# Turning an attention kernel's z by DMA instead of TensorE, and masking its maximum pass on VectorE

### What is the reference?

```python
# resid 2 x 2048 x 256, 16 heads of 64, float32 everywhere
q, k, v = (einsum('bsd,dhk->bshk', resid, W) for W in (W_Q, W_K, W_V))
scores = einsum('bqhc,bshc->bhqs', q, k) / sqrt(64)
scores = where(triu(ones, k=1), -1e6, scores)          # causal
z = einsum('bhqs,bshc->bqhc', softmax(scores), v)
x = layernorm(resid + einsum('bqhc,chd->bqd', z, W_out) + b_out)
# then a feed-forward layer, 256 -> 1024 -> 256, on dequantized weights, added to x, and a layernorm
```

### What was edited?

The turns of z leave TensorE and the lanes. ScalarE now copies `z_pair` out of SBUF as a 16-bit high part, GpSimd subtracts for the low part, and one DMA for each unit and query block turns both parts into `z_T`. The matmul that added the mask to a diagonal chunk is gone; on such a chunk VectorE adds a mask held in SBUF and takes the maximum in one instruction, which also writes the masked scores back to PSUM. In a row of v the column of ones stands behind the high part, a column of zeros follows, and the low part starts at an even place. The order table is another one.

```diff
--- before.py
+++ after.py
@@ -36,9 +36,9 @@
 NQ = S // QB
 NBLK = 2 * NQ
 TPB = QB // P
-VW = 2 * C + 1
-VS = VW + 1
 VZ = C + 1
+V_LO = C + 2
+VS = V_LO + C
 START = 1
 LAG = 3
 NP = 5
@@ -95,27 +95,27 @@
 AHEAD_SLOTS, AHEAD_GROUPS, AHEAD_CHUNKS, AHEAD_TURNS = 2, 6, 12, 2
 
 PATTERN = """
-cccccsppsstcppos
-ccscsscps
...
-gsppppppposscs
-z
+cccscspcsptcs
+cpposscscccs
...
+pgpppspspppss
+oz
 """.split()
 MAXES = 4
 Z_BANKS = 1
@@ -228,7 +228,7 @@
 
 
 RING_AT = places(("chunk", "turn", "values", "group", "peaks", "scales"))
-LANE_AT = places(("scores", "out"))
+LANE_AT = places(("scores",))
 
 
 def peaks_before(at):
@@ -251,7 +251,7 @@
             return ctx.enter_context(nc.semaphore(name))
 
         ident_b = sb("ident_b", [P, P], BF16)
-        mask_q = sb("mask_q", [P, P], BF16)
+        mask_q = sb("mask_q", [P, QB], BF16)
         mask_k = sb("mask_k", [P, P], BF16)
         row_sel = sb("row_sel", [TPB, TPB, P], F16)
         ones = sb("ones", [32, P])
@@ -273,8 +273,8 @@
         row_max = sb("row_max", [P, MAXES, TPB, NQ])
         neg_max = sb("neg_max", [P, 2, TPB])
         z_rcp = sb("z_rcp", [P, 2, TPB])
-        z_pair = sb("z_pair", [P, 2, TPB, 2, C])
-        z_full = sb("z_full", [P, QB])
+        z_pair = sb("z_pair", [P, 2, TPB, 2 * C])
+        z_parts = sb("z_parts", [P, 2, 2, TPB, 2 * C], F16)
         wo_raw = shared[0][:, 0:PAIRS * D].rearrange("p (g d) -> p g d", g=PAIRS)
         wo_parts = shared[1][:, :].bitcast(F16).rearrange("p (a g d) -> p a g d", a=2, g=PAIRS)
         wo_full = shared[0][:, PAIRS * D:2 * PAIRS * D].rearrange("p (g d) -> p g d", g=PAIRS)
@@ -313,7 +313,8 @@
         probs_split = sem("probs_split")
         slot_used = sem("slot_used")
         rcp_ready = sem("rcp_ready")
-        z_done, z_split = sem("z_done"), sem("z_split")
+        z_done, z_hi_done, z_split = sem("z_done"), sem("z_hi_done"), sem("z_split")
+        z_turned = [sem(f"z_turned{q}") for q in range(NQ)]
         wo_loaded, wo_hi_done = sem("wo_loaded"), sem("wo_hi_done")
         block = ctx.enter_context(nc.Block())
 
@@ -378,6 +379,15 @@
                 sp.wait_ge(x_split_late, NQ)
                 sp.dma_start(wo_raw, wout).then_inc(wo_loaded, 16)
 
+            def turn_outputs(m, q):
+
+                reach(sp, z_stored, 16 * m)
+                sp.sem_inc(passed, 1)
+                sp.wait_ge(z_split, m * NQ + q + 1)
+                sp.sem_inc(passed, 1)
+                sp.dma_start_transpose(z_T[:, q, :, :].rearrange("p a (t c) -> p (a t) c", t=TPB),
+                                       z_parts[:, q % 2, :, :, :].rearrange("p a t c -> p (a t c)")).then_inc(z_turned[q], 16)
+
             def store(m):
 
                 if m == UNITS - 1:
@@ -386,8 +396,9 @@
                     sp.wait_ge(z_stored, 16 * PAIRS)
                     sp.dma_start(shared[0][:, :].bitcast(F16).rearrange("p (g t) -> p g t", g=PAIRS),
                                  zT_dram[0].rearrange("p g a t -> p g (a t)")).then_inc(early_in, 16)
-                sp.wait_ge(z_split, NQ * m + NQ)
-                sp.sem_inc(passed, 1)
+                for q in range(NQ):
+                    sp.wait_ge(z_turned[q], 16 * m + 16)
+                    sp.sem_inc(passed, 1)
                 b, p = m // PAIRS, m % PAIRS
                 sp.dma_start(zT_dram[b * NQ:b * NQ + NQ, :, p:p + 1, :, :].rearrange("q p g a t -> p q (g a t)"),
                              z_T[:, :, :, :].rearrange("p q a t -> p q (a t)")).then_inc(z_stored, 16)
@@ -401,6 +412,8 @@
                     copy_group(m, *x)
                 if what == "load_wo":
                     load_wo(m)
+                if what == "out":
+                    turn_outputs(m, *x)
                 if what == "store":
                     store(m)
         @block.gpsimd
@@ -411,14 +424,14 @@
             nc.gpsimd.memset(mask_k[:, :], 0.0).then_inc(consts, 1)
             nc.gpsimd.memset(row_sel[:, :, :], 0.0).then_inc(consts, 1)
             nc.gpsimd.memset(ones[:, :], 1.0).then_inc(consts, 1)
-            nc.gpsimd.memset(v[:, :, :, :, 0:1], 1.0).then_inc(consts, 1)
-            nc.gpsimd.memset(v[:, :, :, :, VW:VS], 0.0).then_inc(consts, 1)
+            nc.gpsimd.memset(v[:, :, :, :, C:VZ], 1.0).then_inc(consts, 1)
+            nc.gpsimd.memset(v[:, :, :, :, VZ:V_LO], 0.0).then_inc(consts, 1)
             pool.wait_ge(consts, 8)
             for m in (ident, ident_b):
                 nc.gpsimd.affine_select(out=m[:, :], in_=m[:, :], compare_op=ALU.not_equal, fill=1.0, base=0,
                                         pattern=[[-1, P]], channel_multiplier=1).then_inc(consts, 1)
 
-            nc.gpsimd.affine_select(out=mask_q[:, :], in_=mask_q[:, :], compare_op=ALU.is_ge, fill=NEG, base=0,
+            nc.gpsimd.affine_select(out=mask_q[:, QB - P:QB], in_=mask_q[:, QB - P:QB], compare_op=ALU.is_ge, fill=NEG, base=0,
                                     pattern=[[-1, P]], channel_multiplier=1).then_inc(consts, 1)
             nc.gpsimd.affine_select(out=mask_k[:, :], in_=mask_k[:, :], compare_op=ALU.is_ge, fill=NEG, base=0,
                                     pattern=[[1, P]], channel_multiplier=-1).then_inc(consts, 1)
@@ -444,8 +457,9 @@
 
             def low_z(m, q):
 
-                pool.wait_ge(lane_read, LANE_AT[("out", m, q)] + 1)
-                nc.gpsimd.tensor_tensor(z_T[:, q, 1, :], z_full[:, :], z_T[:, q, 0, :], ALU.subtract).then_inc(z_split, 1)
+                pool.wait_ge(z_hi_done, m * NQ + q + 1)
+                nc.gpsimd.tensor_tensor(z_parts[:, q % 2, 1, :, :], z_pair[:, q % 2, :, :], z_parts[:, q % 2, 0, :, :],
+                                        ALU.subtract).then_inc(z_split, 1)
 
             def low_wo(u):
 
@@ -531,14 +545,11 @@
                 nc.scalar.activation(p_full[:, at % NP, to], lane_bank(a)[:, P * f:QB], ACT.Exp,
                                      scale=1.0 / SCORE).then_inc(lane_read, 1)
 
-            def out_rows(m, q):
-
-                a = LANE_AT[("out", m, q)]
-                reach(act, z_stored, 16 * m)
-                reach(act, z_split, NQ * m + q)
-                act.wait_ge(lane_ready, a + 1)
-                nc.scalar.activation(z_T[:, q, 0, :], lane_bank(a), ACT.Copy)
-                nc.scalar.activation(z_full[:, :], lane_bank(a), ACT.Copy).then_inc(lane_read, 1)
+            def high_z(m, q):
+
+                reach(act, z_turned[(q + 2) % NQ], 16 * (m + q // 2))
+                act.wait_ge(z_done, m * NBLK + 2 * q + 2)
+                nc.scalar.activation(z_parts[:, q % 2, 0, :, :], z_pair[:, q % 2, :, :], ACT.Copy).then_inc(z_hi_done, 1)
 
             def split_wo(u):
 
@@ -558,7 +569,7 @@
                 if what == "scores":
                     probs(m, *x)
                 if what == "out":
-                    out_rows(m, *x)
+                    high_z(m, *x)
                 if what == "wo":
                     split_wo(*x)
 
@@ -571,15 +582,20 @@
 
                 t = slice(TPB * u, TPB * u + TPB)
                 full = bank_of(r).rearrange("p (t h c) -> p t h c", t=TPB, h=2)
-                nc.vector.tensor_copy(v[:, m % 2, t, :, 1:1 + C], full).then_inc(v_hi_ready, 1)
+                nc.vector.tensor_copy(v[:, m % 2, t, :, 0:C], full).then_inc(v_hi_ready, 1)
                 dve.wait_ge(v_hi_ready, m * NQ + u + 1)
-                nc.vector.tensor_tensor(v[:, m % 2, t, :, 1 + C:1 + 2 * C], full, v[:, m % 2, t, :, 1:1 + C],
+                nc.vector.tensor_tensor(v[:, m % 2, t, :, V_LO:VS], full, v[:, m % 2, t, :, 0:C],
                                         ALU.subtract).then_inc(ring_read, 1)
 
             def chunk(r, m, n, t, c):
 
-                nc.vector.reduce_max(row_max[:, n % MAXES, t, c:c + 1], bank_of(r)[:, 0:chunk_width(n, t, c)],
-                                     AX.X).then_inc(ring_read, 1)
+                w = chunk_width(n, t, c)
+                bank, most = bank_of(r)[:, 0:w], row_max[:, n % MAXES, t, c:c + 1]
+                if c == block_of(n)[1]:
+                    nc.vector.tensor_tensor_reduce(out=bank, in0=bank, in1=mask_q[:, QB - w:QB], scale=1.0, scalar=NEG,
+                                                   op0=ALU.add, op1=ALU.max, accum_out=most).then_inc(ring_read, 1)
+                else:
+                    nc.vector.reduce_max(most, bank, AX.X).then_inc(ring_read, 1)
                 if ("chunk", n, t, c) == chunks_of(n)[-1]:
 
                     dve.wait_ge(ring_read, r + 1)
@@ -619,12 +635,10 @@
                 at = m * NBLK + n
                 dve.wait_ge(slot_used, m * NSLOT + SLOTN[n] + 1)
                 z = z_bank(at)
-                nc.vector.reciprocal(z_rcp[:, at % 2, :], z[:, :, 0]).then_inc(rcp_ready, 1)
+                nc.vector.reciprocal(z_rcp[:, at % 2, :], z[:, :, C]).then_inc(rcp_ready, 1)
                 dve.wait_ge(rcp_ready, at + 1)
-                last_turned = m * NQ + q - 2
-                if last_turned >= 0:
```

(48 more changed lines are left out.)

### What does the profiler show before the change?

How to read it: one execution, slowest core, us unless ns; L and a number is a source line. 1 busy time by engine, 2 the same in 40 slices (tenths; PEclk the granted TensorE clock), 3 DMA queues, 4 the chain that set the end, 5 groups by cost and what they waited for, 6 DMA issues and landing times. The chain is left out here.

```text
span 1865.5 us, 54744 instructions
## 1 busy us (share of the span) xinstructions
PE 1767.3 (95%) x22604; PEld 1275.7 (68%) x22604; DVE 1357.0 (73%) x2652; ACT 1545.1 (83%) x3221; POOL 1357.5 (73%) x806
## 2 busy tenths in 40 slices
PE   3799999999999999999999999999999997899997
PEld 2466676767676767666766676667676665789886
DVE  5977777777777787878787877777777763656563
ACT  2599999999999999999999999999999992455464
POOL 3387878787988888878787879797979893333232
PEclk8899999999999999999999999999999998999998
DMA  3003010101010101010101010101010206231200
GB/s 121 15 8 87 8 41 8 42 6 41 6 39 10 39 11 38 11 61 11 43 9 42 8 42 8 41 8 42 8 41 8 69 20 221 83 120 69 91 12 23
DMA packets 45623, 75.09 MB, mean 40 GB/s; under 512 B 5568, under 2 KB 32448, under 8 KB 44224
## 3 DMA queue, kind: packets, MB, share of 16 engines
q1 hardware_dynamic: 45376, 71.59, 12.2%
HBM read 33.82 MB, written 20.97 MB: 29 GB/s over the span
## 5 line engine op out<-in xcount | busy, mean ns | idle before, releaser
L442 POOL TENSOR_TENSOR p_lo<-p_full,p_hi 128x1024 f16<-128x1024 f32 (+1 forms) x640 | 1162.9, 1840 | 209.6 <-ACT p_full L531 205.6
L581 DVE TENSOR_REDUCE row_max<-psum 128x1 f32<-128x512 f32 (+3 forms) x1280 | 714.8, 603 | 130.5 <-PE psum L793 78.7
L530 ACT ACTIVATE p_hi<-psum 128x512 f16<-128x512 f32 (+3 forms) x1280 | 716.2, 560 | 92.5 <-PE psum L831 59.1
L531 ACT ACTIVATE p_full<-psum 128x512 f32<-128x512 f32 (+3 forms) x1280 | 724.5, 566 | 0.0
L851 PE MATMUL psum<-v,p_hi 128*128 128x65 f16 x4352 | 486.2, 193 | 4.4 <-POOL p_lo L442 3.4
L853 PE MATMUL psum<-v,p_hi 128*128 128x64 f16 x4352 | 488.2, 195 | 0.0
L855 PE MATMUL psum<-v,p_lo 128*128 128x65 f16 x4352 | 484.2, 192 | 0.0
L851 PEld LDWEIGHTS psum<-v,p_hi 128*128 128x128 f16 x4352 | 408.4, 96 | 68.6 <-POOL p_lo L442 7.5
L853 PEld LDWEIGHTS psum<-v,p_hi 128*128 128x128 f16 x4352 | 405.8, 97 | 60.9 <-issue 0.3
L825 PE MATMUL psum<-qa,ka 128*128 128x512 f16 (+3 forms) x1280 | 440.4, 347 | 6.3 <-ACT p_full L531 6.0
L829 PE MATMUL psum<-qb,kb 128*128 128x512 f16 (+3 forms) x1280 | 444.6, 347 | 0.7 <-DVE qb L595 0.6
(11 more groups left out here) (129 smaller groups left out, 2789.3 us busy)
## 6 DMA issues: line engine op xcount, KB each, us to landing
zT_dram<-z_T SPq DMA_DIRECT2D x16, 1024.0 KB, 4.3
z_rest<-zT_dram SPq DMA_DIRECT2D x5, 2048.0 KB, 9.6
qb<-qa SPq DMA_DIRECT2D x128, 64.0 KB, 1.9
ka<-ka SPq DMA_DIRECT2D x128, 64.0 KB, 1.9
shared_z<-zT_dram SPq DMA_DIRECT2D x3, 2048.0 KB, 9.9
shared_z<-xT_dram SPq DMA_DIRECT2D x8, 512.0 KB, 7.5
xs<-x_dram SPq DMA_DIRECT2D x8, 512.0 KB, 10.2
out_dram<-res SPq DMA_DIRECT2D x8, 512.0 KB, 3.3
```

What stands on the lines that cost most here:

```text
L442: nc.gpsimd.tensor_tensor(p_lo[:, at % NP, cols], p_full[:, at % NP, cols], p_hi[:, at % NP, cols], ALU.subtract).then_inc(probs_split, 1)
L530: nc.scalar.activation(p_hi[:, at % NP, to], lane_bank(a)[:, P * f:QB], ACT.Exp, scale=1.0 / SCORE)
L531: nc.scalar.activation(p_full[:, at % NP, to], lane_bank(a)[:, P * f:QB], ACT.Exp, scale=1.0 / SCORE).then_inc(lane_read, 1)
L581: nc.vector.reduce_max(row_max[:, n % MAXES, t, c:c + 1], bank_of(r)[:, 0:chunk_width(n, t, c)], AX.X).then_inc(ring_read, 1)
```

### How long did it take before?

| | before |
|---|---|
| time, median of 3 runs | 1865.37 us (1865.35 to 1868.72) |
| the profiled execution: time, span | 1867.29 us, 1865.5 us |
| TensorE matmul busy | 1767.3 us (95%), 22604 instructions |
| ScalarE, GpSimd, VectorE busy | 1545.1 (83%), 1357.5 (73%), 1357.0 us (73%) |
| mask matmuls of the maximum pass (L796) | 512, mean 220 ns |
| turns of z on TensorE (L866) | 256, mean 277 ns |
| low part of z on GpSimd (L448) | 64, mean 1155 ns |
| DMA, share of the 16 engines' span on the main queue | 12.2% |

### Did it help?

Change in run time: -2.4%.

The changed kernel takes 1822.35 us (median of 4 runs, 1821.08 to 1823.2) beside 1865.71 us for the kernel before on the same chip: a ratio of 0.9764 (95% interval 0.9747 to 0.978), 43 us less. The profiled execution took 1821.08 us, its span is 1819.0 us.

The account below looks back on a forecast made before the run. TensorE was taken to bound the kernel where the change acts. Mask matmuls 30, turns 39 and idle time 16 made 85 us at most; with 12 given back, 1865 - 85 + 12 = 1792 us, between 1770 and 1835.

Parts of the forecast that it names:

- TensorE bounds, and what leaves its stream shortens the kernel: Attention units, 60 to 1640 us: TensorE idle only 52 us, so removed work shortens the span unless another engine limits.
- The term of the turns: TensorE's 256 turns of z: 39.4 us busy, taken out of its stream.
- that term (30 us): TensorE's 512 mask matmuls, 0.06 us each from start to next start: about 30 us taken out.
- The 16 us of idle time before the turns: TensorE's 16.5 us idle before turns of z, mostly waiting for lanes ScalarE had not read, counted as gain.
- The 12 us given back for new waits: About 12 us added: ScalarE closer behind TensorE, and the ring's banks held longer.
- It stays under TensorE: VectorE's masked maximum adds at most 50 us for 512 chunks to 1200 us of work, still below TensorE.
- v's places were said to change little: v's new places in the products should change little; no size given.
- The way to the slower side: Long turning DMAs hold up q and k copies, or turns take 30 us each, 1920 us; slower: chance 0.09.

### Why was the prediction right, and what its sum got wrong?

- **TensorE bounds, and what leaves its stream shortens the kernel: right.** The change took 43 us off 1865.7 us because 512 mask matmuls, 256 turns of z and a slower form of the products' low-part matmul left TensorE's stream, which was busy for 1452 of the 1487 us of the attention units. By the starts in the trace of before a mask matmul holds the stream 56 ns and a turn 109 ns: 28.7 + 27.8 us, and TensorE's matmul time fell by 57.5 us. With z turned by DMA alone the kernel took 1845.89 us, 21 us less than before; with the mask on VectorE alone 1854.32 us, 12.6 us less; with v's new places alone 1862.43 us, about 3 us less (ratio 0.9985, 0.9974 to 0.9995). The new order table took at most a few microseconds more (1825.87 us with the old one beside 1822.35). These four add up to some 40 of the 43 us.
- **The term of the turns was too large: 39 us, and it is 28.** The prediction took the busy time of the group, 39.4 us. That counts the tail of the last matmul of each four, in which the next instruction already starts. Four turns hold the stream 0.44 us from the first one's start to the next instruction, 64 times. For the mask matmuls the prediction did go by starts, and that term (30 us) was right.
- **The 16 us of idle time before the turns were counted as gain and did not come.** TensorE stood there for a lane, one of the PSUM banks that take scores and turned z, that ScalarE had yet to read. Without the turns it stands for the same lanes before the scores: counted once, from the starts, TensorE waited 24.4 us for lanes before the change (17.2 us of them ahead of the turns), 21.6 us with the DMA turns alone and 25.4 us after the change. A wait for another engine's pace does not go with the instruction that happened to stand in it.
- **The 12 us given back for new waits: the size was near, the kinds were not.** The prediction named ScalarE coming closer behind TensorE, and the ring's banks (the PSUM banks out of which VectorE takes the rows' maximum) being held longer. In the attention units the waits grew from 43.7 to 53.6 us, by 9.9 us; but those for ScalarE's lanes grew by 1.0 us and those for the maximum, which holds the ring's banks, by 0.1 us. The rest is 4.8 us for GpSimd's low parts of the probabilities and 5.4 us for other work of VectorE, and the waits for copies of k fell by 1.6 us. That the size came out is luck.
- **"It stays under TensorE" was true of VectorE's total, and the move of the mask still had a price.** VectorE's busy time, in which overlapping instructions count once, rose by 15 us (1357.0 to 1372.0); by the median steps from start to start the 512 masked maxima hold it some 41 us longer (an estimate), and the prediction had allowed 50. With the mask moved alone, 12.6 us came out of 28.7 us: TensorE's waits rose from 43.7 to 56.1 us, by 6.0 us for copies of k, 2.3 for the maximum and 1.9 for lanes, and time at the lower clock by 3.1 us. With the mask added on both engines the waits stayed at 44.3 us, so the longer maximum alone does not bring them. The new table took back little of it: with the old one the kernel took 1825.87 us beside 1822.35, as TensorE waited less for the maximum (3.9 us beside 11.8) and more for lanes and low parts.
- **One wait was not foreseen: 8.5 us at the border.** SyncE issues DMAs in the order of its list. The load of the first batch's z for the feed-forward stage stood behind the last turning DMA and went out at 1505.73 us; before it went out 65 us ahead of the last product. The border between the stages grew from 5.4 to 13.9 us. With the load issued ahead of the last turn it was 7.3 us, and the kernel took 1818.03 us.
- **v's places were said to change little: nearly right.** They gave 3 us, about 0.15%.
- **The way to the slower side did not come up.** A turning DMA lands in 3.1 us where the prediction allowed some 25 us, and the copies of q and k behind it land in 1.9 us as before.

Put together, for the attention units: by the median steps 59.5 us come out with masks, turns and v's places, 9.9 us go back into waits, and the time at the lower clock is the same within 0.3 us, which makes 50 us; the border takes 8.5 us back, the start and the feed-forward stage give 5 us that no run explains. That is 46.5 us between the two profiled executions, and 43 us between the medians. The forecast of 1792 us was 30 us too low: 11 us are the turns' size, 16 the lane waits that stayed, and 8.5 the border, against which stand v's 3 us and the unexplained 5 us. The measured time is inside the range that was given because that range reached 43 us above the forecast, and not because the sum was close.

### What carries over to other kernels?

Price an instruction that leaves a full stream by the distance from its start to the next one's, not by the busy time of its group; and count the idle time before it as gain only if nothing behind it waits for the same engine. When a stream gets shorter, it runs into whatever was just behind it, here lanes, copies and low parts as well as the engine that took the work; so compare the sum of all waits, each counted once, since a new order can take one wait away and lengthen another. A new DMA with a wait in an in-order queue holds up every later load in the list: look for loads that were ready long before and put them ahead of it.

### What did the runs show of the hardware?

The step of a 64-column 16-bit matmul changes with the places of its operands. With v's low part at place 65 and z's columns at 1, 4352 of them held the stream 147.7 us, 34 ns in the median, more than the 65-column ones beside them (29 ns); with both at even places, 140.2 us and 33 ns. So the places explain a part of the difference only, and the steps of the two products beside it grew by 4.5 us in all. Which of the two operands matters was not separated.

A wait of TensorE can cost more than its length. In the kernel with the mask added twice TensorE stood 1.96 us for a lane at 202.6 us, and the granted clock fell to 1.2 GHz just behind it. Two stretches of ten microseconds and TensorE's timeline in the first of them show it (columns as above; start us, us, instruction), and then the same stretches of the kernel before:

```profile
200.00:210.00 10.00, 8.04 (x90) 5.71 (x89) 6.60 (x15) 8.97 (x22) 9.22 (x6) 0.83 0.00 0
296.00:306.00 10.00, 8.04 (x105) 5.93 (x102) 6.00 (x13) 8.97 (x23) 8.92 (x7) 0.83 0.01 2
...
204.52 0.85 PE L871 MATMUL psum<-ident,z_pair 128*128 128x128 f32 x4 [1.96 <-ACT p_full L531]
205.16 0.26 PE L856 MATMUL psum<-v,p_hi 128*128 128x65 f16 x1
205.24 0.24 PE L858 MATMUL psum<-v,p_hi 128*128 128x64 f16 x1
205.29 0.24 PE L860 MATMUL psum<-v,p_lo 128*128 128x65 f16 x1
205.34 0.25 PE L856 MATMUL psum<-v,p_hi 128*128 128x65 f16 x1
```

```profile
200.00:210.00 10.00, 8.67 (x148) 6.44 (x149) 5.42 (x10) 10.00 (x25) 9.40 (x6) 1.00 0.01 2
296.00:306.00 10.00, 10.00 (x144) 7.18 (x142) 4.75 (x8) 8.86 (x20) 9.00 (x6) 0.83 0.01 2
```

With the mask added twice the clock's mean is 0.83 in both stretches, and three product matmuls take 0.18 us from 205.16 to 205.34 where three took 0.09 us at the full clock. The wait in both stretches stands before a turn on TensorE. It is not followed by the lower clock each time: the kernel before has four such waits of 1.96 and 1.97 us, at 104.6, 199.4, 293.2 and 388.0 us, and the clock fell behind the one at 293.2 us alone, where with the mask added twice it fell behind all four. What decides this, no run shows. In the kernel with z turned by DMA alone the longest wait for a lane is 1.6 us, and no step between its first and its last product lies next to a stretch at the lower clock.
